# Gathers tied to VectorE's progress in a four-layer graph network, and a final normalisation split in two

### What does this kernel compute?

```python
# layer 0: a 32x32 matrix for each edge type
msg = jnp.einsum('ei,eio->eo', feat[src], weight[etypes])
# layer 1: msg = x[src] * edge_weight[:, None];  layer 2: msg = x[src]
# layer 3: weights from a small network on the edge's features
h = jax.nn.relu(edge_feat @ W1 + b1)
w_000, w_011, w_101, w_110 = split((h @ W2 + b2).reshape(e, 4, 8, 8))
m0 = ALPHA * (einsum('ei,eio->eo', s_e * sh0, w_000) + C110 * einsum('eim,em,eio->eo', v_e, sh1, w_110))
m1 = ALPHA * (einsum('ei,em,eio->eom', s_e, sh1, w_011) + einsum('eim,eio->eom', v_e * sh0, w_101))
# each layer: x = layernorm(x + segment_sum(msg, dst)); layer 3 adds si_w0, si_w1 products of x
```

### What was edited?

GpSimd's gathers of the first layer wait, every six, for one more half strip of VectorE; the first round's three chunks are gathered without such a wait. Those of the last layer wait, every four, for one more group of messages, the first four chunks without it. In the last three rounds of the last layer, now unrolled on VectorE and ScalarE, blocks 0 to 55 are normalised between the chunks and stored by themselves; the other eight follow after the last chunk with a second store. The general path for other inputs stays as it was.

```diff
+PACE_3 = 3
+PACE_0 = 6
+DONE = 56
+LAST = 3
...
-            def gather_chunk(l, s):
+            def gather_chunk(l, s, pace=None):
                 pool.wait_ge(idx_in[s], pool.snap(due[s]))
                 pool.reg_add(due[s], due[s], 16)
                 for j in range(TILES):
+                    if pace is not None:
+                        pace(j)
                     pool.indirect_dma_start(
...
-                with looped(pool, 0, ROUNDS):
+                halves = pool.alloc_register("halves_due")
+                pool.reg_mov(halves, 4 * SLOTS)
+                def halves_made(s):
+                    def pace(j):
+                        if (s * TILES + j) % PACE_0 == 0:
+                            pool.wait_ge(half_ready, pool.snap(halves))
+                            pool.reg_add(halves, halves, 2)
+                    return pace
+                for s in range(TRIO):
+                    gather_chunk(0, s)
+                with looped(pool, 1, ROUNDS):
                     for s in range(TRIO):
-                        gather_chunk(0, s)
+                        gather_chunk(0, s, halves_made(s))
...
-                gather(3)
+                messages = pool.alloc_register("messages_due")
+                pool.reg_mov(messages, GROUP * (SLOTS - PACE_3) + 2)
+                def messages_made(j):
+                    if j % GROUP == 0:
+                        pool.wait_ge(msg_ready, pool.snap(messages))
+                        pool.reg_add(messages, messages, 1)
+                pool.wait_ge(rows_out[2], 16)
+                for s in range(SLOTS):
+                    gather_chunk(3, s)
+                with looped(pool, 1, ROUNDS):
+                    for s in range(SLOTS):
+                        gather_chunk(3, s, messages_made)
...
+            def square_done(part_of):
+                act.wait_ge(done_steps, 2)
+                for b in range(DONE * part_of // 3, DONE * (part_of + 1) // 3):
+                    a = act.activation(sq[:, b, :], acc[:, b, :], ACT.Square, bias=neg_mean[:, b:b + 1])
...
+            def scale_done(part_of):
+                act.wait_ge(done_steps, 7)
+                for b in range(DONE * part_of // 3, DONE * (part_of + 1) // 3):
+                    a = act.activation(xn[:, b, :], acc[:, b, :], ACT.Identity, scale=st3[:, b:b + 1],
+                                       bias=shift[:, b:b + 1])
+                if part_of == 2:
+                    a.then_inc(done_steps, 1)
+                    act.wait_ge(done_steps, 8)
+                    act.dma_start(node_rows(out)[:, 0:DONE, :], xn[:, 0:DONE, :]).then_inc(rows_out[3], 16)
...
+                for n in range(LAST * SLOTS):
+                    c = CHUNKS - LAST * SLOTS + n
+                    chunk3(c, n % SLOTS, c // SLOTS, following=c + 1 < CHUNKS)
+                    if n in (4, 5, 6):
+                        square_done(n - 4)
+                    if n == 8:
+                        deviation_done()
+                    if n >= 9:
+                        scale_done(n - 9)
+                last_rows()
...
+                for n in range(0 if wide else LAST * SLOTS):
+                    c = CHUNKS - LAST * SLOTS + n
+                    messages(c, n % SLOTS, c // SLOTS)
+                    add_chunk(3, c - 1, (n - 1) % SLOTS, wide)
+                    release(c)
+                    if n == 2:
+                        means_done()
+                    if n == 7:
+                        squares_done()
+                    if n == 8:
+                        scales_done()
                 add_chunk(3, CHUNKS - 1, SLOTS - 1, wide, bank_t)
                 dve.wait_ge(added[3], CHUNKS + 1)
-                normalise(3)
+                if wide:
+                    normalise(3)
+                else:
+                    normalise_rest()
```

More of the change, by code:

```diff
@@ L277, in build @@
         st3 = sb("st3", [P, BLOCKS])
+        neg_mean = sb("neg_mean", [P, DONE])
+        shift = sb("shift", [P, DONE])
         psum = ctx.enter_context(nc.psum_tensor("psum", [P, 8, 512], F32))
@@ L387, in build @@
         msg_ready = sem("msg_ready")
+        done_steps = sem("done_steps")
         folded_ready = sem("folded_ready")
@@ L876, in _ @@
             hidden_units(0, 0)
-            with looped(act, 0, ROUNDS - 1) as it:
+            with looped(act, 0, ROUNDS - LAST) as it:
                 for s in range(SLOTS):
                     chunk3(it * SLOTS + s, s, it)
-            for s in range(SLOTS):
-                chunk3(CHUNKS - SLOTS + s, s, ROUNDS - 1, following=s + 1 < SLOTS)
-            normalise(3)
-            act.wait_ge(rows_out[3], 16)
+            def square_done(part_of):
[4 more added lines that the diff above has]
+                    a.then_inc(done_steps, 1)
@@ new lines, in deviation_done @@
+            def deviation_done():
+                act.wait_ge(done_steps, 4)
+                act.activation(st2[:, 0:DONE], st1[:, 0:DONE], ACT.Sqrt, bias=epsc_out[:, :], scale=1.0 / F
+                               ).then_inc(done_steps, 1)
+            def scale_done(part_of):
[3 more added lines that the diff above has]
+                                       bias=shift[:, b:b + 1])
+                if part_of == 2:
+                    a.then_inc(done_steps, 1)
+                    act.wait_ge(done_steps, 8)
+                    act.dma_start(node_rows(out)[:, 0:DONE, :], xn[:, 0:DONE, :]).then_inc(rows_out[3], 16)
@@ new lines, in last_rows @@
+            def last_rows():
+                rest = slice(DONE, BLOCKS)
+                act.wait_ge(sq_done, 2 * 3 + 1)
+                act.activation(sq[:, rest, :], cen[:, rest, :], ACT.Square).then_inc(sq_done, 1)
+                act.wait_ge(std_done, 2 * 3 + 1)
+                act.activation(st2[:, rest], st1[:, rest], ACT.Sqrt, bias=epsc_out[:, :], scale=1.0 / F
+                               ).then_inc(std_done, 1)
+                act.wait_ge(x_ready, 3 + 1)
+                act.dma_start(node_rows(out)[:, rest, :], xn[:, rest, :]).then_inc(rows_out[3], 16)
+                act.wait_ge(rows_out[3], 32)
@@ new lines, in _ @@
+            regular = is_regular(act)
+            with act.If(regular):
+                for n in range(LAST * SLOTS):
[8 more added lines that the diff above has]
+                last_rows()
@@ L885, in _ @@
+            with act.Else():
+                with looped(act, ROUNDS - LAST, ROUNDS - 1) as it:
+                    for s in range(SLOTS):
+                        chunk3(it * SLOTS + s, s, it)
+                for s in range(SLOTS):
+                    chunk3(CHUNKS - SLOTS + s, s, ROUNDS - 1, following=s + 1 < SLOTS)
+                normalise(3)
+                act.wait_ge(rows_out[3], 16)
         @block.tensor
@@ L1377, in _, with normalise_rest @@
             dve.tensor_copy(oi(w2[:, Q_END:WN]), raw[:, 2]).then_inc(w3_ready, 1)
+            def normalise_rest():
+                at = slice(DONE, BLOCKS)
+                rows_of = [P, BLOCKS - DONE, F]
+                link(dve.tensor_reduce(st1[:, at], acc[:, at, :], AX.X, ALU.add))
+                link(dve.tensor_scalar(st1[:, at], st1[:, at], 1.0 / F, None, ALU.mult))
+                dve.tensor_tensor(cen[:, at, :], acc[:, at, :], st1[:, at].unsqueeze(2).to_broadcast(rows_of),
+                                  ALU.subtract).then_inc(sq_done, 1)
+                dve.wait_ge(sq_done, 2 * 3 + 2)
+                dve.tensor_reduce(st1[:, at], sq[:, at, :], AX.X, ALU.add).then_inc(std_done, 1)
+                dve.wait_ge(std_done, 2 * 3 + 2)
+                link(dve.reciprocal(st3[:, at], st2[:, at]))
+                dve.tensor_tensor(xn[:, at, :], cen[:, at, :], st3[:, at].unsqueeze(2).to_broadcast(rows_of),
+                                  ALU.mult).then_inc(x_ready, 1)
             def normalise(l, by_gathers=True):
@@ L1862, in last_layer @@
                     release(s)
-                with looped(dve, 1, ROUNDS) as it:
+                with looped(dve, 1, ROUNDS if wide else ROUNDS - LAST) as it:
                     for s in range(SLOTS):
@@ L1867, in last_layer, with means_done, squares_done, scales_done @@
                         release(it * SLOTS + s)
+                def means_done():
+                    dve.wait_ge(added[3], CHUNKS - LAST * SLOTS + 1)
+                    dve.tensor_reduce(st1[:, 0:DONE], acc[:, 0:DONE, :], AX.X, ALU.add).then_inc(done_steps, 1)
+                    dve.wait_ge(done_steps, 1)
+                    dve.tensor_scalar(neg_mean[:, :], st1[:, 0:DONE], -1.0 / F, None, ALU.mult).then_inc(done_steps, 1)
+                def squares_done():
+                    dve.wait_ge(done_steps, 3)
+                    dve.tensor_reduce(st1[:, 0:DONE], sq[:, 0:DONE, :], AX.X, ALU.add).then_inc(done_steps, 1)
+                def scales_done():
+                    dve.wait_ge(done_steps, 5)
+                    dve.reciprocal(st3[:, 0:DONE], st2[:, 0:DONE]).then_inc(done_steps, 1)
+                    dve.wait_ge(done_steps, 6)
```

(8 more changed lines are left out.)

### What does the profiler show before the change?

The page is one execution under the profiler, slowest core; times in us unless marked ns, Lnnn a source line. Parts: engine busy times, 40 slices in busy tenths (PEclk is TensorE's granted clock), DMA queues, the critical chain, the costliest instruction groups (busy, mean ns, idle before and its releaser), DMA issues.

```text
span 9418.3 us, 117068 instructions
## 1 busy us (share of the span) xinstructions
PE 6121.2 (65%) x38929; PEld 4566.3 (48%) x38930; DVE 4272.7 (45%) x8292; ACT 2973.6 (32%) x7181; POOL 3933.3 (42%) x4168
## 2 busy tenths in 40 slices
PE   6555555555555555556568477777777777777777
PEld 3355555545545454533234355555555555555555
DVE  3344444444444444411011356555555655655656
ACT  3332322333323332300000243443444344344344
POOL 2333344333333334354440444444444444444442
PEclk6666666666666666766668566666666666666666
DMA  8322222333333333377679000000000000000000
GB/s 264 141 100 104 103 101 96 121 118 114 114 114 114 114 114 114 118 261 263 241 234 295 20 17 18 17 17 17 18 17 17 18 17 17 18 17 17 17 19 15
DMA packets 596615, 865.34 MB, mean 92 GB/s; under 512 B 170817, under 2 KB 418690, under 8 KB 579458
## 3 DMA queue, kind: packets, MB, share of 16 engines
q1 hardware_dynamic: 363858, 385.79, 12.9%
q10 hardware_dynamic: 99504, 406.06, 10.8%
q0 software_dynamic: 133120, 71.57, 4.2%
HBM read 455.19 MB, written 406.85 MB: 92 GB/s over the span
## 4 chain that ended last, share of the span: by engine, by line
PE 34%; another core or an unknown queue 26%; issue 20%; DVE 12%; ACT 5%; DMA 2%; ACTq 1%; DVEq 0%; SPq 0%
PE psum L1010 10%; PE psum L962 8%; PE psum L1185 5%; PE psum L1066 4%; PE psum L1176 3%; DVE arena L1840 3%; DVE arena L1826 3%; DVE arena L1818 2%; ACT arena L748 2%; PE psum L1096 1%; DVE q_sum L1833 1%; DMA arena<-adj 1%; DVE arena L1814 1%; PE psum L1033 1%
## 5 line engine op out<-in xcount | busy, mean ns | idle before, releaser
L614 POOL DMA_INDIRECT gathered<-rel_table,idx x2048 | 1932.9, 944 | 2726.3 <-DMA idx<-key_i 2040.5
L614 POOL DMA_INDIRECT gathered<-x_rows,idx x2048 | 1937.7, 946 | 2502.0 <-DMA idx<-in_src 1589.1
L1010 PE MATMUL psum<-arena 64*128 64x128 f32 x8192 | 790.9, 355 | 1389.5 <-ACT arena L748 866.7
L1185 PE MATMUL psum<-w,arena 65*128 65x256 f32 x4096 | 1519.6, 540 | 103.6 <-DVE arena L1818 61.7
L1010 PEld LDWEIGHTS psum<-arena 64*128 64x128 f32 x8192 | 709.2, 257 | 1458.3 <-ACT arena L747 908.9
L747 ACT COPY arena<-psum 128x512 f32<-128x512 f32 x1024 | 602.1, 588 | 2548.1 <-remote 1631.4
L1185 PEld LDWEIGHTS psum<-w,arena 65*128 65x128 f32 x4096 | 1122.2, 281 | 411.4 <-issue 110.0
L962 PE MATMUL psum<-arena 128*128 128x184 f32 x4096 | 985.9, 399 | 158.3 <-issue 154.8
L962 PEld LDWEIGHTS psum<-arena 128*128 128x128 f32 x4096 | 892.4, 247 | 323.5 <-issue 300.5
L1818 DVE TENSOR_TENSOR arena<-psum,arena 128x256 f32<-128x256 f32 x1536 | 704.8, 486 | 314.4 <-ACT arena L862 168.7
L1502 DVE TENSOR_TENSOR arena<-iota,psum 128x2048 f32<-128x2048 f32 x128 | 292.5, 2285 | 1207.2 <-PE psum L1010 945.9
(11 more groups left out here) (217 smaller groups left out, 5638.5 us busy)
## 6 DMA issues: line engine op xcount, KB each, us to landing
adj<-arena ACTq DMA_DIRECT2D x128, 2048.0 KB, 6.4
arena<-adj SPq DMA_DIRECT2D x93, 2048.0 KB
counts<-arena ACTq DMA_DIRECT2D x128, 512.0 KB, 7.3
arena<-counts SPq DMA_DIRECT2D x64, 1024.0 KB, 11.8
arena<-adj SPq DMA_DIRECT2D x40, 1024.0 KB
rel_table<-table_out ACTq DMA_DIRECT2D x32, 1024.0 KB
rel_table<-arena ACTq DMA_DIRECT2D x32, 1024.0 KB
gathered<-rel_table,idx POOLq DMA_INDIRECT x2048
```

Source lines behind the costliest of these rows:

```text
L614: pool.indirect_dma_start(gathered[:, s, j, :], None, rows[l], bass.IndirectOffsetOnAxis(ap=idx[:, s, j:j + 1], axis=0),).then_inc(group_i ...
L1010: mm = pe.matmul(psum[:, 2 * r + a, 2 * HIS * i:2 * HIS * (i + 1)], oh_lo[h][rows_of, u, :], oh_both[h][rows_of, u, :, :].rearrange("p k c ...
L1185: mm = pe.matmul(pair[g % 2][:, WN * q:WN * q + WN], hidden[:, s % 2, q, P * g:P * g + P], w2[:, :], start=True, stop=True)
```

### What were the times without the change?

| what | before |
|---|---|
| time, median of 3 runs (lowest to highest) | 9348.64 us (9328.12 to 9374.58) |
| profiled execution, its time / its span | 9420.17 us / 9418.3 us |
| TensorE matmul, weight load | 6121.2 us (65%), 4566.3 us (48%) |
| VectorE | 4272.7 us (45%) |
| ScalarE | 2973.6 us (32%) |
| GpSimd | 3933.3 us (42%) |
| DMA, mean | 92 GB/s |

### What did the forecast say?

It took stalls that come with GpSimd's gather bursts, not a full engine, as the limit. From 9349 us it took 260 us (VectorE's waits), 330 us (ScalarE's) and 5 us (the end): about 8750 us, range 8150 to 9330.

### What happened to the run time?

The edit saved 7.1% of the run time.

The kernel after takes 8696.13 us (median of 4 runs, 8633.42 to 8735.91) against 9354.34 us before (median of 4 runs): a ratio of 0.9292, with a 95% interval of 0.9231 to 0.9352. Its profiled execution took 8735.91 us, with a span of 8734.1 us against 9418.3 us before.

The account below looks back on a forecast made before the run.

Parts of the forecast that it names:

- The first step: Last layer and long first layer: no engine is full; the limit is a stall that comes with GpSimd's bursts of gathers.
- The second step: Bursts of sixteen gathers become bursts of four or six with room between them, so much of the stall goes.
- A quarter of VectorE's unexplained waits ahead of its first product with the edge weights: Saving counted ahead of VectorE's first product: 260 us, a quarter of 1038.7 us of unexplained waits.
- A fifth of ScalarE's waits ahead of the copies of the strips: Saving counted ahead of ScalarE's strip copies: 330 us, a fifth of 1631.4 us.
- The end: Final normalisation, 21 us: 10 us off with eight blocks left, less 5 us for new passes in the last rounds.
- The rival way: Gathers cost the same however spaced, short bursts stall handoffs anew: about 9450 us; slower by over 0.5% given 0.12.

### Why the prediction held in its size but not in its steps

The forecast was 8750 us with a range of 8150 to 9330 us; measured were 8696.13 us, a ratio of 0.9292. The main cause is that the waits break GpSimd's run of gathers in the last layer: with those waits alone taken out, the message stretch, from the first to the last group of messages of that layer, was back from 3618 to 4096 us (4090 before) and the kernel took 9199 us. Breaks that GpSimd makes by itself, with no wait for VectorE, shorten that stretch too, to 3915 us with 1.4 us in the middle of each chunk's sixteen gathers and to 3250 us with 4.2 us (beside this last one the kernel before ran 1.3% faster too, 9260 instead of 9380 us).

The first step was that the limit is a stall that comes with the bursts of gathers, with VectorE idle for 12.12 us near the end of one. It held, and it was larger than the waits of 1038.7 us from which the forecast counted: without any gather the last layer's stretch takes 2579 us, 1511 us less than before and 1039 us less than after, with VectorE busy 95% of the time.

The second step was that the change cuts bursts of sixteen into bursts of four, with room between them. This step failed. VectorE, while nothing holds it up, makes a group of messages in about 4.5 us while four gathers take 5 us, so the wait is mostly met before it is reached and gathers go on in one run: of 205 runs in the last layer 117 have twelve gathers, 40 eight and only 44 four. The wait bites once VectorE has stalled, and then holds the next gather back, for 7.50 us at one place of the trace. What the change does is mostly to let a stall end after the twelfth gather instead of the sixteenth. The forecast's own rows had both numbers, 4.48 us for a group and 4 x (0.94 + 0.30) us for four gathers, and did not set them against each other.

The terms of the sum were mis-sized both ways. A quarter of VectorE's unexplained waits ahead of its first product with the edge weights, 260 us, stood for the last layer: that row fell by 207 us (1038.7 to 831.6), but the layer gained 472 us, since all idle time ahead of the product fell by 356 us (1286.6 to 930.3), whatever it was put down to, and that ahead of the multiplications behind it, which wait mainly for ScalarE, by 152 us (314.4 to 162.2). TensorE, stalled less, was also granted a higher clock: a mean of 0.64 in the stretch from 5400 to 8200 us before, 0.71 from 5200 to 8000 us after. Its matmuls for the edge weights took 442 ns each on average instead of 540. In the trace before, eight of them took 3.75 us behind the stall of 12.12 us, at a granted clock of 0.50, and 1.99 us near the kernel's end, at 1.00; these are the two levels, 1.2 and 2.4 GHz. How much of the 472 us the clock gave by itself no run separates. A fifth of ScalarE's waits ahead of the copies of the strips, 330 us, stood for the first layer: the row fell by 178 us (1631.4 to 1453.1) and the strips by 198 us. The end was put at 5 us net and gave 13 us from the last group's start; the normalisation itself went from 21.5 to 9.5 us. The terms, 595 us together, fell 89 us short of the 684 us between the two profiled executions, because the larger errors, 212 us too little and 132 us too much, partly cancel; that the sum came so near is in part luck.

The rival way, that every gather costs its neighbours the same however it is spaced, did not hold: the same gathers with one break of 4.2 us in the middle of each chunk's sixteen and no wait on VectorE took 3250 us in the last layer's message stretch, with a break of 1.4 us 3915 us, with none 4096 us. That gathers merely start later was not it either in the last layer: with one wait a chunk, started as late but unbroken, the stretch took 211 us more than before, and the kernel 9517 us. Nor does the length of a run settle a stall alone: with those unbroken runs of sixteen and some 14 us between them stalls filled 34% of the stretch, with the break of 4.2 us, where 76 of 170 runs again had sixteen gathers, 15.5%. What sets the length of a stall beside the run's length stays open. In the first layer unbroken bursts that start late keep 89 of the 198 us, so place and break share that gain there.

One more cause lies near, that GpSimd and VectorE block each other at their shared access to SBUF. The rows speak against it: a gather takes 944 to 946 ns before and 947 to 950 after, VectorE's product 421 and 423 ns, and ScalarE and TensorE stand still as well. The Trainium skill's page "SBUF — State Buffer" (section "SBUF: two separate sides") says that in certain cases, such as a VectorE instruction in a two-port mode, whichever of the two starts first holds the shared port pair for its whole instruction while the other blocks. No row of this trace shows such a block: neither a gather nor a product takes longer.

What a run of gathers holds up inside the chip can be narrowed down. TensorE, ScalarE, VectorE and SyncE are all slowed at once, and in the kernel before one ScalarE instruction that waits only for ScalarE's own results came 5.83 us late: that points to something that all of them share, the supply of instructions or the delivery of semaphores. In the last layer it is not the loading of instructions from memory. The page counts 102 packets with 1.67 MB on the larger of the two instruction queues before and after, 16 KB a packet, which agrees with the blocks of 16 KiB in which, by the Trainium skill's page "Runtime: NRT & Kernel Launch" (section "Instruction fetch mechanics"), each engine's instructions are refilled. In the kernel before, stalls go on all through 5600 to 9200 us, and the only queues with packets in that stretch (packets, MB, share of 16 engines) are those of the gathers and of the plain transfers:

```profile
q0 software_dynamic: 57213, 29.41, 4.7%
q1 hardware_dynamic: 47952, 33.67, 3.5%
```

The trace's records of semaphores show what comes late. The ScalarE instruction just named (L731) waited for a semaphore that ScalarE's own passes ahead of it (L718) raise; the last of these ended at 6993.96, the semaphore was raised at 6999.68, and ScalarE went on at 6999.78. In the kernel after, two groups of edge-weight matmuls ended at 6007.86 and 6010.18, their semaphores were raised at 6019.01 and 6019.10, and VectorE's product started at 6019.12. All 119 stalls above 3 us ahead of that product end within 0.3 us of such a semaphore, and in 115 of them it comes more than 1 us behind the end of the last matmul that raises it, 6.6 us in the median. Without gathers in the last layer the same semaphore comes 0.014 us (median) behind the matmul, and 1 of 513 later than 1 us. So the engines mostly wait for results whose instructions have ended, by their records, but whose semaphore is held back while gathers run. The ends of matmuls are modelled; that of the ScalarE instruction is not, and it shows the same. With gathers a part of these updates also has no record (some 450 of 512 are recorded in the kernel after), so whether the recording itself takes part is open, and so is what holds the semaphores up.

### What carries over to other kernels?

Where many small indirect DMAs run back to back, look for idle time of all engines at once near the end of the run, and price it by a kernel without the gathers; here it was 1511 us of a layer of 4090 us. Break the run with a pause longer than the others need to get going again: here they went on some 2 to 3 us behind the last gather, a pause of 1.4 us was worth 181 us of that layer and one of 4.2 us some 850 us. A tie to the consumer's progress breaks the run where it is meant to only if the consumer is slower than the gathers. Before forecasting that a wait spaces work out, set the waited-for engine's period against the work released by one wait.

### What did the runs show of the hardware?

In the last layer of the kernel before stalls of VectorE mostly begin around the eighth gather of a run, 9 to 10 us after its start; in the kernel after they end a median of 2.4 us, with unbroken late runs 3.1 us, behind its last gather. In the kernel before 78 of 143 ended while gathers still ran, so the end of the run is not the only way out. While gathers run, semaphores of TensorE and ScalarE are often raised several us behind the instruction that raises them (median 6.6 us in the stalls of the kernel after, 0.014 us without gathers), while neither a gather nor VectorE's product gets longer. A 128 x 512 counter took 1.60 us at the start of the kernel and 0.56 us in the pauses (1.27 us for two one after the other), which is why the first break came out at 1.4 us. Unbroken runs that start one group of messages later are worse than before by 211 us: where a long run falls in a chunk matters too.
